# Routed experts of a two-layer network: two sets of two sequences against four sets of one sequence

## The chip, the cores and the metric

The kernel runs on one core of a Trainium2 chip. Its engines work at the same time and meet at semaphores: PE (TensorE, matmuls; PEld is its weight load), DVE (VectorE), ACT (ScalarE), POOL (GpSimd) and SP (SyncE, which here only issues transfers). The metric is the device time of one launch in microseconds. The profile has a clock of its own: its span is a little shorter than the device time of the same execution.

## The reference

Input x is 4 sequences of 1024 tokens of 128 values. The network is twice: layer norm, an attention s, a feed-forward part g, and `x = x + s * silu(g)`. Layer 0 has a differential softmax attention and a feed-forward part with 4-bit weights; layer 1 has a linear attention and a mixture of 8 experts. The change touches the last:

```python
router_logits = x @ wg.T
topk_w, topk_idx = jax.lax.top_k(softmax(router_logits), 2)
topk_w = topk_w / sum(topk_w)
h1, h3 = x @ w1[e].T, x @ w3[e].T          # 256 x 128 weights each, for expert e
y = (silu(h1) * h3) @ w2[e].T
out = sum over the two chosen experts e of topk_w[e] * y[e]
```

Everything is float32. Each token goes to exactly two of the eight experts, so 4096 tokens make 8192 rows of expert work.

## The kernel before

The kernel has phases, each ending in a barrier of all engines at which POOL clears the phase's semaphores (`phase`, lines 80 to 97): setup, projection, softmax attention (about 130 to 472 us of the profile), linear attention with routing (474 to 610 us) and experts (611 to the end).

Softmax attention: SP stages the keys and queries of the next units (line 658), each once the unit two before has been scored. Ahead of that loop it fills the DRAM tensor `slots` with zeros in 26 transfers (line 654), of rows of 129 values (516 bytes).

Linear phase: each engine runs `turn(u)` for the 4 sequences. DVE normalises the tokens (`stat`, `norm`) into `rows`, picks both experts of each token (`first_choice`, from line 1109, to `second_choice`), and after sequences 1 and 3 `place_pairs` (lines 1156 to 1171) gives every pair of token and expert its place in the set's expert-sorted list. A set is two sequences: 4096 pairs, with each expert's part rounded up to tiles of 128, hence `SLOTS` = 39 tiles, 78 in both sets. PE counts ranks for this in `count_ranks`. POOL adds the residual (`add_x`, line 1245), on which the next turn's `stat` waits, and then scatters rows to their places in DRAM with indirect DMAs of 128 rows (line 947): in turns 1 and 2 those of set 0, and after the last turn 6 of set 1 (`SOON`). A row carries a 129th word, the row number at which its result belongs; a second copy of all rows is made for the second choice (line 1047). At the end of the phase POOL waits until these scatters have landed, and SP loads the first tiles.

Expert phase: 13 bodies of 6 tiles (`BODY`), most in hardware loops (line 1527). PE's order for a tile is `up` (line 1790, 512 columns, weights of the tile's expert), the transpose of a later tile (1781), `turn_a` of the tile before (1801) and `down` of the one before that (1812). The expert numbers come as 3-bit digits of one word for each body, loaded into a register (1819); `down` reuses the digits that `up` has worked out. ACT makes the tanh and two copies, DVE the rest of silu, the product (1649) and the copy out of the one bank `ps_y` into `y_out` (1662, two buffers of three tiles). POOL sends each finished tile's 128 rows to their result rows with an indirect DMA (1604), after copying three result row numbers (1599). In its first five bodies POOL also scatters the other 26 parts of set 1 in between. SP loads three tiles at a time.

The results of 512 tokens are then combined, called a hand here: one plain load of 512 KB by SP (1553), weighing by POOL (1610) and DVE (1666) or ACT (1755), sum (1671), tanh, two products by DVE (1676, 1680), the residual added by POOL (1614), and the store (1557). Four of eight hands run among the tiles of set 1, four behind the last tile.

## Time and profile before

| | |
|---|---|
| median of three runs | 825.81 us (822.59 to 826.52) |
| the profiled execution | 824.34 us device time, span 822.6 us |
| last matmul of a tile ends / last copy out of `ps_y` ends | 788.4 / 788.7 us |
| PE, DVE, ACT, POOL busy | 76%, 72%, 58%, 43% of the span |
| indirect DMAs on POOL | 64 of rows, 78 of results |
| TensorE's granted clock, mean | 0.87 of full |

How to read it: the timeline gives start and duration in us, the engine, the source line, the operation, what it writes and reads, and in brackets how long the engine had been idle and what released it. "issue" is a release that the profile shows no cause for. Engine names with a q are the engine's instruction queue: waits, register operations, branches and drains. GB/s is what the core's 16 DMA engines moved.

### The profile page before, as it was taken

How to read it: one execution, taken by the hardware profiler on the slowest of the kernel's cores; microseconds unless marked ns; L12 is line 12 of the kernel's file. 1: busy time of each engine (PE TensorE's matmuls, PEld its weight loads, DVE VectorE, ACT ScalarE, POOL GpSimd, SP SyncE). 2: the span in 40 equal slices, each digit the busy share in tenths (PEclk: the TensorE clock that was granted, in tenths of full speed). 3: DMA queues.
4: the chain of work that ended last, by engine and by line, in shares of the span. 5: the costliest groups of instructions: out<-in, count | busy, mean ns of one | idle time of the engine just before them, and what ended most of it. 6: DMA issues, size and time to landing. Idle time of an engine off the chain costs nothing. (4 is left out here: it accounts for less than half of the span.)

```text
span 822.6 us, 14081 instructions
## 1 busy us (share of the span) xinstructions
PE 629.0 (76%) x4241; PEld 324.2 (39%) x4242; DVE 589.5 (72%) x1424; ACT 480.6 (58%) x828; POOL 356.2 (43%) x506
## 2 busy tenths in 40 slices
PE   1366555999999999999999728877759877998920
PEld 1244332333333333333333216656536544654510
DVE  3899996779797979797977676797625443586734
ACT  2356665899999999999999512223324333444430
POOL 0234353234343434344433211117635777666653
PEclk9776865999999999999999956868759999999965
DMA  4200005940000000000000040012112222334241
GB/s 120 75 14 26 26 1 109 153 94 27 26 25 25 25 25 25 25 25 25 25 27 2 1 154 26 26 32 72 51 50 71 74 77 64 107 89 127 67 134 51
DMA packets 52978, 45.31 MB, mean 55 GB/s; under 512 B 5936, under 2 KB 47216, under 8 KB 52688
## 3 DMA queue, kind: packets, MB, share of 16 engines
q1 hardware_dynamic: 45600, 34.97, 16.5%
q0 software_dynamic: 4544, 9.35, 3.3%
q10 hardware_dynamic: 2800, 0.58, 0.3%
q8 instruction: 16, 0.26, 0.1%
q14 instruction: 18, 0.15, 0.1%
HBM read 15.72 MB, written 16.59 MB: 39 GB/s over the span
## 5 line engine op out<-in xcount | busy, mean ns | idle before, releaser
L733 ACT ACTIVATE attend_prob<-attend_ring 128x1024 f32<-128x1024 f32 (+1 forms) x320 | 280.0, 951 | 17.0 <-PE attend_ring L859 15.0
L682 POOL TENSOR_SCALAR_AFFINE_SELECT attend_prob<-attend_prob 128x256 f32<-128x256 f32 x256 | 117.2, 481 | 144.2 <-ACT attend_prob L733 143.9
L879 PE MATMUL attend_ps_o<-attend_prob,attend_v_slot 128*32 128x512 f32 (+3 forms) x1536 | 157.3, 498 | 0.0
L859 PE MATMUL attend_ring<-attend_qk_slot 32*128 32x512 f16 (+3 forms) x768 | 93.0, 334 | 15.5 <-ACT attend_prob L733 8.8
L1604 POOL DMA_INDIRECT expert_outputs<-expert_y_out,expert_goal_now x78 | 77.1, 988 | 53.1 <-POOL expert_goal_now L1599 20.3
L1790 PE MATMUL expert_ps_h<-w,expert_x_t 128*128 x156 | 89.9, 660 | 0.5 <-ACT expert_x_t L1724 0.5
L1737 ACT ACTIVATE expert_tanh<-expert_ps_h 128x256 f32<-128x256 f32 x78 | 30.0, 385 | 95.2 <-PE expert_ps_h L1790 95.2
L947 POOL DMA_INDIRECT slots<-rows,slot_index x64 | 61.5, 962 | 41.0 <-issue 41.0
L859 PEld LDWEIGHTS attend_ring<-attend_qk_slot 32*128 32x128 f16 x768 | 25.8, 91 | 130.5 <-ACT attend_prob L733 45.5
L1812 PE MATMUL expert_ps_y<-w,expert_hidden_t 128*128 x312 | 53.2, 294 | 14.4 <-DVE expert_y_out L1662 13.5
L1646 DVE SCALAR_TENSOR_TENSOR expert_silu<-expert_tanh,expert_ps_h 128x256 f32<-128x256 f32 x78 | 32.7, 419 | 42.6 <-ACT expert_tanh L1737 42.5
L879 PEld LDWEIGHTS attend_ps_o<-attend_prob,attend_v_slot 128*32 128x32 f32 x1536 | 33.7, 108 | 45.0 <-issue 37.8
L1812 PEld LDWEIGHTS expert_ps_y<-w,expert_hidden_t 128*128 128x128 f32 x312 | 42.2, 196 | 21.8 <-issue 20.4
L396 POOL TENSOR_TENSOR project_parts_k<-project_rotated_k,project_parts_k 128x1024 f16<-128x1024 f32 x8 | 17.1, 2132 | 57.2 <-ACT project_parts_k L438 57.2
L475 PE MATMUL project_ps_qkv<-att_w,project_xn_t 128*128 128x384 f32 x64 | 33.4, 685 | 6.5 <-issue 3.7
L1662 DVE COPY expert_y_out<-expert_ps_y 128x128 f32<-128x128 f32 x78 | 22.3, 286 | 21.3 <-DMA expert_outputs<-expert_y_out,expert_goal_now 16.4
L776 DVE STREAM_TRANSPOSE attend_o_t<-attend_ps_o 128x512 f32<-128x512 f32 x32 | 22.9, 717 | 17.3 <-PE attend_ps_o L879 17.3
L1801 PE MATMUL expert_ps_a<-ident,expert_hidden 128*128 128x128 f32 x156 | 31.2, 283 | 5.4 <-DVE expert_hidden L1649 5.3
L1395 PE MATMUL linear_ps_c<-att_w,linear_xn_turned 128*128 128x384 f32 x64 | 30.2, 606 | 6.2 <-DVE linear_qk L1143 6.2
L1649 DVE TENSOR_TENSOR expert_hidden<-expert_silu,expert_ps_h 128x256 f32<-128x256 f32 x78 | 32.8, 420 | 2.7
L464 PE MATMUL project_ps_turn<-ident,project_parts_q 128*128 128x128 f16 x128 | 16.4, 269 | 23.7 <-ACT qk_parts L407 22.9
L1728 ACT ACTIVATE expert_hidden_t<-expert_ps_a 128x256 f32<-128x256 f32 x78 | 30.3, 389 | 6.2 <-PE expert_ps_a L1801 5.7
(235 smaller groups left out, 1223.0 us busy)
## 6 DMA issues: line engine op xcount, KB each, us to landing
attend_qk_slot<-qk_parts SPq DMA_DIRECT2D x16, 512.0 KB, 2.9
slots<-attend_zeros SPq DMA_DIRECT2D x26, 193.5 KB, 9.5
x_pairs<-slots SPq DMA_DIRECT2D x26, 193.5 KB, 2.6
expert_y_in<-expert_outputs SPq DMA_DIRECT2D x8, 512.0 KB, 4.8
xn_all<-project_xn SPq DMA_DIRECT2D x8, 256.0 KB, 2.3
w<-w_laid SPq DMA_DIRECT2D x1, 2048.0 KB, 7.7
rows<-rows SPq DMA_DIRECT2D x4, 512.0 KB, 3.6
out<-expert_result SPq DMA_DIRECT2D x8, 256.0 KB, 2.4
```

The costliest lines, as they stand in the source:

```text
L475: ins = nc.tensor.matmul(qkv4[:, j, 0:3 * C], xn_t[odd][:, j * P:(j + 1) * P], m.att_w[:, 0:3 * C], start=True, stop=True)
L682: ins = nc.gpsimd.affine_select(out=edge, in_=edge, compare_op=ALU.is_ge, fill=0.0, base=0, pattern=[[0, 2], [1, P]], channel_multiplier=-1)
L733: nc.scalar.activation(probs(k, pair)[:, :, 0:width], scores[:, :, 0:width], ACT.Exp, scale=HD ** -0.5).then_inc(exp_made[u][pair], 1)
L859: ins = nc.tensor.matmul(dst[:, s * QC + at:s * QC + at + cols], qk_slot[slot][rows, T + j * P:T + (j + 1) * P], qk_slot[slot][rows, qc * ...
L879: ins = nc.tensor.matmul(ps_o[RB * s:RB * (s + 1), off:QC], v4[slot][:, j, s], probs(k, s // 2)[:, s % 2, at:at + cols], start=j == 0, sto ...
L947: pool.indirect_dma_start(m.slots, bass.IndirectOffsetOnAxis(m.slot_index[g][c][:, j:j + 1], 0), m.rows[c][:, t * ROW:(t + 1) * ROW], None ...
L1604: pool.indirect_dma_start(m.outputs, bass.IndirectOffsetOnAxis(goal_now[i][:, j:j + 1], 0), y_out[i][:, j * P:(j + 1) * P], None).then_inc ...
L1646: nc.vector.scalar_tensor_tensor(out=silu[c], in0=th[c], scalar=1.0, in1=ps_h[c][:, 0:EI], op0=ALU.add, op1=ALU.mult).then_inc(silu_made[s ...
L1649: nc.vector.tensor_tensor(act_e[c], silu[c], ps_h[c][:, EI:2 * EI], ALU.mult).then_inc(a_made[s], 1)
L1790: nc.tensor.matmul(ps_h[s % 3], x_t[s % 3], m.w13[:, ds(expert * (2 * EI), 2 * EI)], start=True, stop=True).then_inc(h_made[s], 1)
L1801: ins = nc.tensor.transpose(ps_a[s % 2][:, c * P:(c + 1) * P], act_e[s % 3][:, c * P:(c + 1) * P], m.ident)
L1812: ins = nc.tensor.matmul(ps_y[:, 0:P], act_t[s % 2][:, c * P:(c + 1) * P], m.w2[:, ds(expert * EI + c * P, P)], start=c == 0, stop=c == 1)
```

## The change

- A set is one sequence. `SLOTS` is 23 tiles, so there are 92 tiles instead of 78. Rows are scattered to `slots[g]`, one tensor for each sequence, without the 129th word and without the second copy of the rows. `place_pairs` and `count_ranks` run in every turn, on half as many columns as before.
- POOL scatters a sequence's rows in 16 indirect DMAs (8 token tiles by 2 choices) during the next turn of the linear phase, in four quarters of 4, each after a semaphore of PE; the first quarter stands ahead of `add_x(u + 1)`. Sequence 3's 16 scatters stand in the expert phase, one for each tile (`h_made`). The linear phase doesn't wait for landings any more (the semaphores are held over the barrier).
- The expert phase has no loops. PE loads a word of digits for 8 tiles (`learn`), three for each sequence, and works each digit out anew in `up` and in `down`. Inputs come in four transfers for each sequence, of 6, 6, 6 and 5 tiles. Finished tiles are kept in SBUF for a whole sequence (23 tiles) and stored in four plain transfers by SP.
- The rows of a token are then gathered by POOL: 16 indirect DMAs of 128 rows for each sequence, one for each tile of the next sequence from its fifth tile on; those of sequence 3 behind the last tile. Five hands run among the tiles, three behind them; DVE does the second weighing in all.
- In the attention phase SP stages the next two units once ahead of the zero fill, which is now 16 transfers of rows of 512 bytes.

```diff
@@ -38,14 +38,11 @@
 EXPERTS, EI = 8, 256
-SETS, SET = 2, BATCH // 2
-SLOTS = (SET * 2 * T + EXPERTS * (P - 1)) // P
-ROW = C + 1
-BODY = 6
-TRIO = BODY // 2
-BODIES = SETS * SLOTS // BODY
-SOON = 3
-SPARE = BODY * P
+SLOTS = (2 * T + EXPERTS * (P - 1)) // P
+TB = T // P
+PIECES = [(0, 6), (6, 12), (12, 18), (18, SLOTS)]
+WORD = 8
+WORDS = (SLOTS + 1) // WORD
...
-            sp.wait_ge(zero_made, 1)
-            blank = m.slots.rearrange("(a p r) c -> a p r c", p=P, r=TRIO)
-            for a in range(SETS * SLOTS // TRIO):
-                sp.dma_start(blank[a], bcast(zeros, 1, TRIO)).then_inc(slots_blank, 16)
-            with sp.Fori(0, ITER - 1) as it:
+            def stage_qk(it):
                 for slot in range(2):
                     sp.wait_ge(s_made[NU - 1][1], 2 * it + slot + 1)
                     sp.dma_start(qk_slot[slot], m.qk[:, ds((2 * it + slot + 2) * 2 * T, 2 * T)]).then_inc(qk_staged[slot], 16)
+            stage_qk(0)
+            sp.wait_ge(zero_made, 1)
+            for g in range(BATCH):
+                for start, end in PIECES:
+                    blank = m.slots[g][start * P:end * P].rearrange("(p r) c -> p r c", p=P)
+                    sp.dma_start(blank, bcast(zeros, 1, end - start)).then_inc(slots_blank, 16)
+            with sp.Fori(1, ITER - 1) as it:
+                stage_qk(it)
             for slot in range(2):
                 sp.wait_ge(qk_staged[slot], 16 * ITER)
-            sp.wait_ge(slots_blank, 16 * SETS * SLOTS // TRIO)
+            sp.wait_ge(slots_blank, 16 * BATCH * len(PIECES))
         @block.gpsimd
...
+def load_piece(sp, m, g, i):
+    start, end = PIECES[i]
+    src = m.slots[g][start * P:end * P].rearrange("(n p) c -> p n c", p=P)
+    dst = m.x_in[g % 2][:, start * C:end * C].rearrange("p (n c) -> p n c", c=C)
+    return sp.dma_start(dst, src).then_inc(m.x_loaded[g][i], 16)
+def scatter_tokens(pool, m, g, j, c):
+    pool.indirect_dma_start(m.slots[g], bass.IndirectOffsetOnAxis(m.slot_index[g][c][:, j:j + 1], 0),
+                            m.rows[:, (g * TB + j) * C:(g * TB + j + 1) * C], None).then_inc(m.scattered[g], 16)
...
+            for g in range(2):
+                sp.wait_ge(m.scattered[g], 16 * 2 * TB)
+                for i in range(len(PIECES)):
+                    load_piece(sp, m, g, i)
...
                 if heads:
                     head_norm(u + 2)
-                if u % SET == SET - 1:
-                    place_pairs(u // SET)
                 if not tokens:
                     mask_kv(u)
             run(dve, turn)
-            spell_bodies()
...
+                for n in range(start, end):
+                    scatter_tokens(pool, m, g, n // 2, n % 2)
...
             def turn(u, heads=True, tokens=True, result=True):
+                if result:
+                    pool.wait_ge(qkv_made[1], u + 1)
+                    scatter(u - 1, 0, QUARTER)
                 if tokens:
                     add_x(u + 1)
-                if u == SET - 1:
-                    scatter(0, NOW)
-                if u == SET:
-                    scatter(NOW, 2 * TS)
+                if result:
+                    pool.wait_ge(qkv_made[2], u + 1)
+                    scatter(u - 1, QUARTER, 2 * QUARTER)
+                    pool.wait_ge(qkv_made[3], u + 1)
+                    scatter(u - 1, 2 * QUARTER, 3 * QUARTER)
...
+    held = [*m.scattered, *(s for pieces in m.x_loaded for s in pieces)]
+    with phase(nc, "expert", held) as (sb, bank, sem), ExitStack() as ctx:
+        y_out = [x[:, 0:SLOTS * C] for x in (m.v, m.xn)]
...
+        SUM_AT = [(SLOTS + 16, SLOTS + 18, SLOTS + 20), (2 * SLOTS + 1, 2 * SLOTS + 3, 2 * SLOTS + 5)]
+        def hand_at(t, step):
+            for g in range(BATCH - 1):
+                for k in range(HANDS):
+                    if t == g * SLOTS + SUM_AT[k][step] and g * SLOTS + SUM_AT[k][2] < COUNT:
+                        return g, k
+            return None
+        left = [(g, k) for g in range(BATCH) for k in range(HANDS) if g == BATCH - 1 or g * SLOTS + SUM_AT[k][2] >= COUNT]
...
+            def store_y(g, i):
+                start, end = PIECES[i]
+                sp.wait_ge(y_kept, g * SLOTS + end)
+                dst = m.outputs[g][start * P:end * P].rearrange("(n p) c -> p n c", p=P)
+                sp.dma_start(dst, by_tile(y_out[g % 2][:, start * C:end * C])).then_inc(y_stored[g], 16)
+            def store(g, k):
+                sp.wait_ge(res_made[k], g + 1)
+                sp.dma_start(out_v[:, g * TB + k * TT:g * TB + (k + 1) * TT], by_tile(res[k])).then_inc(stored[k], 16)
+            for g in range(BATCH):
+                for i, (start, end) in enumerate(PIECES):
+                    if g + 2 < BATCH:
+                        if i == 0:
+                            sp.wait_ge(m.scattered[g + 2], 16 * 2 * TB)
+                        sp.wait_ge(x_turned, g * SLOTS + end)
+                        load_piece(sp, m, g + 2, i)
+                    store_y(g, i)
+                    if g >= 2 and i == 0:
+                        store(g - 2, 1)
+                if g >= 1:
+                    store(g - 1, 0)
...
+            def scatter(n):
+                pool.wait_ge(h_made, n + 1)
+                pool.sem_inc(paced, 1)
+                scatter_tokens(pool, m, BATCH - 1, n // 2, n % 2)
+            def gather(g, n):
+                j, c = divmod(n, 2)
+                k, t = divmod(j, TT)
+                pool.indirect_dma_start(y_in[g % 2][k][:, (2 * t + c) * C:(2 * t + c + 1) * C], None, m.outputs[g],
+                                        bass.IndirectOffsetOnAxis(m.slot_index[g][c][:, j:j + 1], 0)).then_inc(y_loaded[k], 16)
+            def gather_paced(g, n):
+                t = (g + 1) * SLOTS + PACE + n
+                pool.wait_ge(h_made, t + 1)
+                if n == 0:
+                    pool.wait_ge(y_stored[g], 16 * len(PIECES))
+                    once(pool, summed[0], g - 1)
+                    once(pool, summed[1], g - 1)
+                pool.sem_inc(paced, 1)
+                gather(g, n)
...
+            PACE = 4
+            for n in range(2 * TB):
+                scatter(n)
+            for g in range(BATCH - 1):
+                for n in range(2 * TB):
+                    gather_paced(g, n)
+                    if n == 2 and g >= 1:
+                        add_x(g - 1, 1)
+                    if n == 11:
+                        weigh_first(g, 0)
+                weigh_first(g, 1)
+                add_x(g, 0)
+            add_x(BATCH - 2, 1)
+            pool.wait_ge(y_stored[BATCH - 1], 16 * len(PIECES))
+            pool.sem_inc(paced, 1)
+            for n in range(2 * TB):
+                gather(BATCH - 1, n)
+            for k in range(HANDS):
+                weigh_first(BATCH - 1, k)
+            for k in range(HANDS):
+                add_x(BATCH - 1, k)
...
                 pe.wait_ge(kvo_kept, u + 1)
-                if u % SET == SET - 1:
-                    pe.wait_ge(route[16], u // SET + 1)
+                pe.wait_ge(route[16], u + 1)
...
+            for t in range(COUNT + 2):
+                if t < COUNT:
+                    activate(t)
+                if t >= 2:
+                    keep_y(t - 2)
+                if hand := hand_at(t, 0):
+                    weigh_second(*hand)
+                if hand := hand_at(t, 1):
+                    weighted_sum(*hand)
+                if hand := hand_at(t, 2):
+                    finish(*hand)
+            for i, (g, k) in enumerate(left):
+                if i >= 1 and left[i - 1][0] < g:
+                    finish(*left[i - 1])
+                weigh_second(g, k)
+                weighted_sum(g, k)
+                if i >= 1 and left[i - 1][0] == g:
+                    finish(*left[i - 1])
+            finish(*left[-1])
...
+            known = {}
+            def learn(t):
+                g, s = divmod(t, SLOTS)
+                if s == 0 or (s + 1) % WORD == 0:
+                    w = (s + 1) // WORD
+                    word = pe.value_load(m.words[0:1, g * WORDS + w:g * WORDS + w + 1], min_val=0, max_val=EXPERTS ** (WORD + 2) - 1)
+                    for i in range(2):
+                        known[t - 2 + i] = word, i
+                    for i in range(2 if s else 3, WORD + 2):
+                        known[t - (2 if s else 3) + i] = word, i
+            def expert(t):
+                word, i = known[t]
+                return (word >> (3 * i)) & (EXPERTS - 1)
...
```

## Rows read from the trace of the kernel before

**Rows 1.** Profile page, part 2: busy tenths, 40 slices of 20.6 us.
```profile
POOL 0234353234343434344433211117635777666653
```

**Rows 2.** Timeline of POOL in the experts, then waits of PE (total us, times, longest).
```profile
641.50 0.96 POOL L947 DMA_INDIRECT slots<-rows,slot_index  x1 [0.30 <-issue]
...
646.02 0.98 POOL L1604 DMA_INDIRECT expert_outputs<-expert_y_out,expert_goal_now  x1 [0.84 <-POOL expert_goal_now L1599]
...
PE expert_ps_y L1812 <- DVE expert_y_out L1662: 13.5, 8, 2.5
```

**Rows 3.** Timeline of PE in the experts: start us, us, then the instruction.
```profile
619.67 1.02 PE L1790 MATMUL expert_ps_h<-w,expert_x_t 128*128 x2
...
708.38 1.12 PE L1790 MATMUL expert_ps_h<-w,expert_x_t 128*128 x2
...
710.66 1.12 PE L1790 MATMUL expert_ps_h<-w,expert_x_t 128*128 x2
...
712.39 1.02 PE L1790 MATMUL expert_ps_h<-w,expert_x_t 128*128 x2
...
714.33 1.12 PE L1790 MATMUL expert_ps_h<-w,expert_x_t 128*128 x2
...
783.13 1.12 PE L1790 MATMUL expert_ps_h<-w,expert_x_t 128*128 x2
```

**Rows 4.** PE's queue by source line: ns min/median/max, first and last start.
```profile
L1812 PEldq ALU_OP  x66: 36/36/36, 618.2 to 787.5; - x66
...
L1819 PEldq TENSOR_LOAD <-body_experts x15: 299/305/898, 611.6 to 784.3; - x15
```

**Rows 5.** Timeline of DVE in the linear phase.
```profile
535.77 1.64 DVE L1083 BATCH_NORM_STATS2 linear_stats<-x 128x6 f32<-128x128 f32 x8
...
565.83 1.63 DVE L1083 BATCH_NORM_STATS2 linear_stats<-x 128x6 f32<-128x128 f32 x8
...
576.24 0.23 DVE L1109 COPY linear_logits<-linear_ps_f 128x64 f32<-128x64 f32 x1 [2.00 <-PE linear_ps_f L1382]
...
594.09 0.15 DVE L1156 TENSOR_SCALAR linear_expert_tiles<-linear_ps_b 128x8 f32<-128x8 f32 x1
...
597.22 0.25 DVE L1171 TENSOR_SCALAR slot_index<-linear_slot 128x16 uint32<-128x16 f32 x2
```

**Rows 6.** Timeline of POOL in the linear phase.
```profile
531.40 2.36 POOL L1245 TENSOR_TENSOR x<-x,linear_gated 128x1024 f32<-128x1024 f32 x1 [23.01 <-DVE linear_gated L1077]
...
561.59 2.36 POOL L1245 TENSOR_TENSOR x<-x,linear_gated 128x1024 f32<-128x1024 f32 x1
```

**Rows 7.** Queue instructions by source line, and the timeline across the phase boundary.
```profile
L955 POOLq DRAIN  x1: 3170/3170/3170, 607.1 to 607.1; - x1
...
L1478 POOLq DRAIN  x1: 9880/9880/9880, 811.3 to 811.3; - x1
...
605.58 1.02 ACT L1327 ACTIVATE attn_out<-linear_ps_b 128x1024 f32<-128x1024 f32 x1 [3.67 <-PE linear_ps_b L1437]
...
611.61 0.66 PE L1781 MATMUL expert_ps_x<-ident,x_pairs 128*128 128x128 f32 x2 [6.06 <-PEq L97]
```

**Rows 8.** Timeline of the tail.
```profile
788.44 0.29 DVE L1662 COPY expert_y_out<-expert_ps_y 128x128 f32<-128x128 f32 x1 [1.18 <-PE expert_ps_y L1812]
...
811.38 1.26 POOL L1614 TENSOR_TENSOR expert_result<-expert_result,x 128x512 f32<-128x512 f32 x1 [0.63 <-DVE expert_result L1680]
```

**Rows 9.** Timeline of DVE while results are combined among the tiles.
```profile
737.75 2.06 DVE L1654 TENSOR_TENSOR expert_goal<-x_pairs,expert_spare_row 128x3 uint32 x1
...
747.20 0.69 DVE L1680 SCALAR_TENSOR_TENSOR expert_result<-expert_y_sum,attn_out 128x512 f32<-128x512 f32 x1 [2.28 <-DMA out<-expert_result]
```

**Rows 10.** GB/s in slices of 140 to 160 and 812 to 816, then a staging issue.
```profile
GB/s 167 138 147 158 131 166 151 163 144 135 148 148 150 189 128 154 140 170 130 154 143 159 158 156 154 159 112 180 164 158 170 157 159 133 153 164 151 142 161 129
...
GB/s 282 292 292 282 297 256 98 0 0 0 0 0 0 0 0 36 236 302 287 297 276 302 276 297 246 67 0 0 0 0 0 0 0 0 0 0 0 0 0 0
...
L658 SPq DMA_DIRECT2D attend_qk_slot<-qk_parts x1: 487/487/487, 199.0 to 199.0; - x1
```

More of the change, by code:

```diff
@@ L79, in phase @@
 @contextmanager
-def phase(nc, label):
-    sems = []
+def phase(nc, label, held=()):
+    sems = list(held)
     with ExitStack() as ctx:
@@ new lines, in gate @@
+            def gate(g, k):
+                act.wait_ge(summed[k], g + 1)
+                nc.scalar.activation(ty[k], y_sum[k], ACT.Tanh, scale=0.25).then_inc(ty_made[k], 1)
+            for t in range(2):
+                keep_x(t)
+            nc.scalar.activation(gap_exp, m.gap, ACT.Exp).then_inc(weigh, 1)
+            for t in range(COUNT + 1):
+                if t < COUNT:
+                    act.wait_ge(h_made, t + 1)
+                    nc.scalar.activation(th[t % 3], ps_h[t % 3][:, 0:EI], ACT.Tanh, scale=0.5).then_inc(th_made, 1)
+                if t + 2 < COUNT:
+                    keep_x(t + 2)
+                if t >= 1:
+                    keep_a(t - 1)
+                if hand := hand_at(t - 1, 1):
+                    gate(*hand)
@@ L1771, in _ @@
+            for hand in left:
+                gate(*hand)
         @block.tensor
         def _(pe):
[L1773 to L1791 removed]
@@ L1862, in build @@
+            for t in range(2):
+                turn_x(t)
+            for t in range(COUNT + 2):
+                if t < COUNT:
+                    learn(t)
+                    up(t)
+                if t + 2 < COUNT:
+                    turn_x(t + 2)
+                if 0 <= t - 1 < COUNT:
+                    turn_a(t - 1)
+                if t >= 2:
+                    down(t - 2)
 def build(nc, io, out):
```

535 lines of the change are left out of this document (150 added, 385 removed).

## Prediction

> **What bounds the kernel now.** I read the page's slices first, then the chain of waits, then timelines of single engines. The slices show POOL, idle for most of the kernel, rising to 7 tenths where the experts begin [rows 1]. The timeline of POOL there has no gap that another engine causes: an indirect DMA takes 0.96 us and the next starts 0.30 later, so 1.26 each, and each third result send waits 0.84 for the copy of the row numbers [rows 2]. With 26 scatters of rows among the sends, POOL sets the pace until about 697; PE's longest waits are for the copy out of `ps_y`, which waits until POOL has sent its buffer [rows 2]. After that PE is the bound. The third view is PE's own timeline: two `up` matmuls follow each other by 1.74 us where nothing disturbs (710.66 to 712.39), by 1.94 where the sequencer has to work out a digit for `down` (712.39 to 714.33), and by 2.28 over the end of a body (708.38 to 710.66) [rows 3]. The fourth is the tail: the last copy out of `ps_y` ends at 788.7, the last addition at 812.6, and then POOL drains until 821.2 [rows 7, 8]. So the experts take from 611.6 to 788.7 (177.1 us) and the tail 33.9.
>
> **The linear phase.** DVE runs almost without gaps, so what is added to it is late. `place_pairs` took 3.3 us, from 594.09 to 597.4 [rows 5]; on half the columns I estimate 2.8 (some of its instructions are of fixed cost). Turn 0 gains one in front of the next `first_choice`: +2.8. Turn 1 has a cheaper one (-0.5), but POOL now issues four scatters ahead of `add_x`: the projection ends when the gate does, about 531.4, and 4 x 1.26 puts `add_x` at 536.4 instead of 531.4 [rows 6]. It takes 2.36, so `stat` can start at 538.9 instead of 535.77 [rows 5]; about 0.5 comes back, since a DVE instruction that ran beside `add_x` is now alone: +2.1. Turn 2: `add_x` moves from 561.59 to 564.7 [rows 6], `stat` from 565.83 to 567.1 [rows 5], +1.3, and the added `place_pairs` fills the 2.0 us in which DVE waited for logits at 576.24 [rows 5], +0.8. Turn 3: -0.5. Sum +6.5 (range +2 to +9: nothing forces POOL's first quarter to end ahead of the gate, and PE may hide part of turn 0). The added rank counts lie on PE, which waits for DVE there. The copy of the rows and its wait for landing disappear; they lay beside other work.
>
> **The phase boundary.** Before, the barrier came from POOL: it waited for its last scatters, then drained for 3.17 us from 607.1 [rows 7]. The drain at the end took 8.55 us after the last addition (9.88 less the 1.3 that the addition still ran) [rows 7, 8]. The first phase had 38 indirect DMAs, the second 104: 0.083 and 0.082 us for each. I take the drain to cost 0.083 for each indirect DMA of the phase. In the linear phase there are 48 now, 4.0 us, but the last quarter ends near 606.3 and there is no wait for landing, so POOL is ready at 610.4. ACT, which ended at 606.6 [rows 7], now ends at 613.1, and is last. With the 1.3 us from barrier to first matmul the experts start at 614.4: +2.8. So 3.7 of the 6.5 hide in POOL's drain.
>
> **The tiles.** 14 more, at PE's pace. The scatters of the last sequence and the gathers come one for each tile: 1.26 of POOL for over 1.74 of PE, so POOL stops being the bound. Per tile: 1.735; no end of a body; but every `down` now works out its digit (two ALU operations of 36 ns more [rows 4], behind the transpose that waits for DVE). One such tile cost 0.20 [rows 3]; the tile after it has that much slack more, so the loss alternates, and I take 0.09. The twelve `learn` take the register load of 0.305 and its arithmetic [rows 4], at some 0.3 exposed each, 0.04 per tile. Pace 1.865 (range 1.74 to 1.94). The first three tiles at the low clock took 611.6 to 619.67, 8.1 us, and the last `up` at 783.13 was 5.6 ahead of the last copy [rows 3, 8]; both stay. So 8.1 + 88 x 1.865 + 5.6 = 177.8.
>
> Five hands among the tiles cost DVE 4 x 0.69 = 2.8 us each [rows 9]. DVE is busy some 1.2 of each tile, so single instructions fit and the pair at the end costs 0.3. One in a sequence meets POOL's weighing of the next hand; an instruction of DVE that found POOL at such work took 2.06 instead of 0.15 [rows 9]. I take 1.2 for each of three, 0.3 for the other steps: 5 us (range 1 to 9). The wait of 2.28 for a store [rows 9] goes, because results have a whole sequence to leave. Experts: 182.8, against 177.1 before. The four stores of a sequence and the loads ahead are hidden: each has several tiles of 1.9 us to land in. The last copy ends at 614.4 + 182.8 = 797.2.
>
> **The tail.** DVE must first finish the hand left over from sequence 2: weighing, sum, tanh, two products, 3.6 us, and POOL adds 1.3, so POOL is free 5.0 after the last copy; the last store of tiles lands by then. This wait stands ahead of all sixteen gathers on POOL's queue. They are all exposed: 16 x 1.26 = 20.2. Then the weighing of both hands, sums, products and two additions, about 8.7 by the 0.7 and 1.3 us of such instructions [rows 8, 9], and the drain, 80 x 0.083 = 6.6, and 1.3 to the end: 41.8 against 33.9, +7.9. No gather stands in this trace. From below its price is bounded by 0.49, the issue of a plain transfer on SP [rows 10], from above by 1.82, a send with its 0.84 wait [rows 2]. I take 1.26, because the scatters are the same instruction with the same row list, the other way round. The ends give -12 and +9.
>
> What is weighed against this: in the rows an indirect DMA occupies POOL 1.26 us. The Trainium skill ("DMA: Bandwidth & Descriptors", Anatomy of one DMA) holds that making descriptors is "small, variable" and that most of about 2 us is the receipt of the write, which sixteen gathers in a row would share; by it the gathers would take some 3 us, not 20, and the sum would be 17 less. The two scatters and the send in the rows speak against it.
>
> **The attention phase.** SP now stages two more units first; the fill starts one unit (some 20.5 us) before the staging issued at 199.0 [rows 10], about 179, and that unit's slot is needed at about 219. The fill wrote rows of 516 bytes at about 152 GB/s; the stores of 512-byte pieces in the tail ran at about 290 [rows 10]. 92 x 64 KiB is 6.03 MB: 21 us at 290, done at 200; 40 us at 152, done at 219, and then PE stands. I take 290, the row with the same size of piece, and cost 0. The skill (same page, How a descriptor splits into AXI transactions) counts 16 beats for an aligned 512 bytes and about 20 for 516 off the boundary, which would make it 32 us and just in time; the rows differ by more than that.
>
> **Sum.** Start +2.8, experts +5.7, tail +7.9: span 822.6 + 16.4 = 839.0. The profiled execution had 1.7 around its span: 840.7. Its 824.34 lies 1.5 under the median of the runs, so I predict 841.
>
> **Rivals.**
> - PE alone sets the pace. All of DVE's and the sequencer's additions fit under 1.735 us a tile and the linear phase's under PE's waits: 11.4 for the pace, 5 for the hands, 2.8 for the start less: 821.5, faster. For it: unrolled tiles in body 12 also ran at 1.74. Against: the 1.94 of [rows 3]. It decides from a pace of 1.74, hands included; a half of it gives 831. Chance 0.12.
> - Gathers are cheap, at 0.5 us or as by the skill's rule: 12 to 17 less, 824 to 829, no change. Chance 0.12.
> - Gathers are dear or wait for landings, at 1.8 us or more: the tail +9, and POOL again at 1.8 a tile holds hands back, 3: 853. Against: the rows of both scatters agree at 1.26. Chance 0.11.
> - The fill is in the way of a staging, as above at 152 GB/s: PE stands for up to 8 us, half of it likely: 846. Chance 0.09.
> - The forecast, 831 to 850: chance 0.56.
>
> Within 0.5% of 825.8 (821.7 to 829.9, about what a measurement can tell) I put the second rival and the weak end of the first: 0.16; faster 0.09; slower 0.75. The range, 823 to 855, leaves out the far end of the first rival and what lies above the third.
>
> **What would show it.** Right: the first `up` near 615; POOL at 1.26 for a gather as for a scatter; `up` to `up` at 1.74 and 1.9 by turns; no idle time of PE for `ps_y`; sixteen gathers in a row behind the last copy, and a drain of some 6.6. Wrong: a pace under 1.78 or over 1.95, a gather that isn't 1.26, `add_x` at its old place, a drain that doesn't follow the count, or PE waiting for `attend_qk_slot` near 219.

## The result and the profile after

The changed kernel takes 839.84 us (838.98 to 840.8), the kernel before 825.75: a ratio of 1.0176, with a 95% interval of 1.0153 to 1.02. It is 14 us slower. Its profiled execution took 839.63 us with a span of 837.9; that of before had 822.6. These 15.3 us are what is divided up here.

The three stretches that the prediction speaks of are the linear phase with its boundary, the experts up to the last copy out of `ps_y`, and the tail. The view by windows gives for each its length, busy us and instructions of PE, PEld, DVE, ACT and POOL, the granted clock, the DMA engines' share and GB/s. Before:

```profile
473.90:611.60 137.70, 90.75 (x426) 71.54 (x427) 94.97 (x304) 34.34 (x74) 47.49 (x50) 0.71 0.18 60
611.60:788.70 177.10, 153.93 (x702) 94.17 (x702) 101.94 (x279) 71.11 (x240) 115.15 (x138) 0.95 0.28 83
788.70:822.60 33.90, 0.00 (x0) 0.00 (x0) 12.44 (x13) 7.19 (x20) 12.27 (x10) 0.51 0.35 97
```

After:

```profile
475.30:619.20 143.90, 90.54 (x428) 71.15 (x428) 95.07 (x332) 34.17 (x74) 57.15 (x57) 0.70 0.20 66
619.20:796.60 177.40, 167.36 (x828) 107.73 (x828) 110.86 (x300) 81.02 (x283) 74.39 (x75) 0.99 0.28 80
796.60:837.90 41.30, 0.00 (x0) 0.00 (x0) 8.97 (x13) 1.89 (x3) 21.94 (x21) 0.51 0.20 59
```

The experts take the same 177 us with 14 tiles more: PE's share of the stretch rose from 87% to 94%, POOL's fell from 65% to 42%. The loss lies around them: 6.2 us in the linear phase and its boundary, 7.4 in the tail, and 1.4 ahead of the linear phase. That last part arose ahead of all that the change touches: PE's first matmul that waits for staged queries and keys came at 137.72 instead of 136.50, and ACT's first instruction at 7.26 instead of 6.68, after code that is the same in both kernels. In the ten profiled executions of the changed kernel and its edits it came from 136.3 to 138.3, and the linear phase began from 473.8 to 476.0. So it varies from one execution to the next.

The linear phase and the boundary, from the timelines of POOL, DVE, ACT and PE and, in the one row of a queue, POOL's drain (ns, then its start):

```profile
535.15 1.19 POOL L950 DMA_INDIRECT slots<-rows,slot_index  x1 [25.48 <-PE linear_ps_c L1369]
540.13 2.36 POOL L1225 TENSOR_TENSOR x<-x,linear_gated 128x1024 f32<-128x1024 f32 x1
542.52 1.64 DVE L1069 BATCH_NORM_STATS2 linear_stats<-x 128x6 f32<-128x128 f32 x8 [3.88 <-POOL x L1225]
573.06 1.64 DVE L1069 BATCH_NORM_STATS2 linear_stats<-x 128x6 f32<-128x128 f32 x8 [3.54 <-POOL x L1225]
593.73 0.96 POOL L950 DMA_INDIRECT slots<-rows,slot_index  x1 [3.46 <-PE linear_ps_c L1369]
612.68 0.96 POOL L950 DMA_INDIRECT slots<-rows,slot_index  x1 [0.30 <-issue]
612.70 1.02 ACT L1301 ACTIVATE attn_out<-linear_ps_b 128x1024 f32<-128x1024 f32 x1 [3.87 <-PE linear_ps_b L1410]
L958 POOLq DRAIN  x1: 13232/13232/13232, 604.4 to 604.4; - x1
619.24 0.66 PE L1712 MATMUL expert_ps_x<-ident,x_in 128*128 128x128 f32 x2 [6.58 <-PEq L95]
```

Two things are to be seen against [rows 5 to 7]. DVE now waits for `add_x` twice, 3.88 and 3.54 us. And in the last turn sixteen scatters follow each other without a gap from 593.73 to 613.64, as late as ACT's last instruction (613.72), and then POOL drains. The row of the drain begins when POOL's queue comes to it, with scatters still to be worked off; it ends at 604.4 + 13.23 = 617.6, 4.0 after the last of them. PE waits 6.58 us for that. (It had waited 6.06 at this boundary before [rows 7], then for POOL's landings and its drain of 3.17.)

The experts, PE's timeline around the load of a word of digits, and its queue by source line (L1717 is `up`, L1732 `down`, L1696 the register load of `learn`):

```profile
673.86 1.12 PE L1717 MATMUL expert_ps_h<-w,expert_x_t 128*128 x2
676.18 1.12 PE L1717 MATMUL expert_ps_h<-w,expert_x_t 128*128 x2 [0.42 <-issue]
677.91 1.02 PE L1717 MATMUL expert_ps_h<-w,expert_x_t 128*128 x2
679.82 1.12 PE L1717 MATMUL expert_ps_h<-w,expert_x_t 128*128 x2
681.55 1.02 PE L1717 MATMUL expert_ps_h<-w,expert_x_t 128*128 x2
...
L1696 PEldq TENSOR_LOAD <-expert_words x12: 297/302/499, 619.3 to 777.2; - x12
...
L1717 PEldq ALU_OP  x184: 36/36/41, 620.1 to 790.4; - x184
...
L1717 PEldq FUSED_REGOPS  x92: 46/46/51, 620.3 to 790.5; - x92
...
L1732 PEldq ALU_OP  x33: 32/36/41, 634.1 to 781.2; - x33
```

Steps of 2.32 (a word is loaded), 1.73, 1.91, 1.73: the first is 0.6 over 1.735, the third 0.18. Of the 92 `down` only 22 work out a digit (33 operations: 11 with one, 11 with two); the others find it in the register that `up` filled (the section on the change says that every `down` works it out anew, which is wrong). Beside these operations of 36 ns each `up` has one register operation of 46 ns (FUSED_REGOPS) and each `down` two.

The tail, from the timelines of DVE and POOL and POOL's queue:

```profile
796.35 0.29 DVE L1607 COPY xn_all<-expert_ps_y 128x128 f32<-128x128 f32 x1 [0.99 <-PE expert_ps_y L1732]
800.23 1.26 POOL L1567 TENSOR_TENSOR expert_result<-expert_result,x 128x512 f32<-128x512 f32 x1 [7.07 <-DVE expert_result L1625]
801.63 0.98 POOL L1547 DMA_INDIRECT expert_y_in<-expert_outputs,slot_index  x1
...
820.41 0.94 POOL L1547 DMA_INDIRECT expert_y_in<-expert_outputs,slot_index  x1 [0.30 <-issue]
...
829.04 1.26 POOL L1567 TENSOR_TENSOR expert_result<-expert_result,x 128x512 f32<-128x512 f32 x1 [0.63 <-DVE expert_result L1625]
L1452 POOLq DRAIN  x1: 7917/7917/7917, 829.0 to 829.0; - x1
```

Sixteen gathers fill 801.63 to 821.35, 1.25 us apart; the last addition ends at 830.30 and the drain 6.65 later.

### The profile page after: what moved, and what is told of

Read it like the earlier page. It is cut to its first block and busy times, and to the rows that moved or that the text cites. A ratio compares the mean times of both kernels' runs of the same rounds, so it can differ in the third digit from the quotient of the medians.

```text
span 837.9 us, 13990 instructions
## 1 busy us (share of the span) xinstructions
PE 644.3 (77%) x4369; PEld 337.9 (40%) x4369; DVE 595.0 (71%) x1472; ACT 484.9 (58%) x854; POOL 334.7 (40%) x463
## 5 line engine op out<-in xcount | busy, mean ns | idle before, releaser
L1717 PE MATMUL expert_ps_h<-w,expert_x_t 128*128 x184 | 100.9, 630 | 6.2 <-issue 2.9
L1547 POOL DMA_INDIRECT expert_y_in<-expert_outputs,slot_index x64 | 61.0, 953 | 80.4 <-PE expert_ps_h L1717 61.3
L1676 ACT ACTIVATE expert_tanh<-expert_ps_h 128x256 f32<-128x256 f32 x92 | 35.3, 383 | 90.5 <-PE expert_ps_h L1717 90.5
L1597 DVE SCALAR_TENSOR_TENSOR expert_silu<-expert_tanh,expert_ps_h 128x256 f32<-128x256 f32 x92 | 38.6, 420 | 58.0 <-ACT expert_tanh L1676 57.7
L1732 PE MATMUL expert_ps_y<-w,expert_hidden_t 128*128 x368 | 59.7, 285 | 0.9 <-DVE xn_all L1607 0.8
L1732 PEld LDWEIGHTS expert_ps_y<-w,expert_hidden_t 128*128 128x128 f32 x368 | 48.1, 191 | 5.5 <-issue 4.2
L1600 DVE TENSOR_TENSOR expert_hidden<-expert_silu,expert_ps_h 128x256 f32<-128x256 f32 x92 | 38.7, 421 | 3.1
L1664 ACT ACTIVATE expert_hidden_t<-expert_ps_a 128x256 f32<-128x256 f32 x92 | 36.0, 392 | 3.3 <-PE expert_ps_a L1724 3.2
L1724 PE MATMUL expert_ps_a<-ident,expert_hidden 128*128 128x128 f32 x184 | 35.4, 274 | 2.6 <-DVE expert_hidden L1600 2.6
L1724 PEld LDWEIGHTS expert_ps_a<-ident,expert_hidden 128*128 128x128 f32 x184 | 22.8, 141 | 30.6 <-DVE expert_hidden L1600 23.2
```

The costliest lines, as they stand in the source:

```text
L1547: pool.indirect_dma_start(y_in[g % 2][k][:, (2 * t + c) * C:(2 * t + c + 1) * C], None, m.outputs[g], bass.IndirectOffsetOnAxis(m.slot_ind ...
L1597: nc.vector.scalar_tensor_tensor(out=silu[c], in0=th[c], scalar=1.0, in1=ps_h[c][:, 0:EI], op0=ALU.add, op1=ALU.mult).then_inc(silu_made, 1)
L1600: nc.vector.tensor_tensor(act_e[c], silu[c], ps_h[c][:, EI:2 * EI], ALU.mult).then_inc(a_made, 1)
L1717: nc.tensor.matmul(ps_h[t % 3], x_t[t % 3], m.w13[:, ds(expert(t) * (2 * EI), 2 * EI)], start=True, stop=True).then_inc(h_made, 1)
L1724: ins = nc.tensor.transpose(ps_a[t % 2][:, c * P:(c + 1) * P], act_e[t % 3][:, c * P:(c + 1) * P], m.ident)
L1732: ins = nc.tensor.matmul(ps_y[:, 0:P], act_t[t % 2][:, c * P:(c + 1) * P], m.w2[:, ds(at + c * P, P)], start=c == 0, stop=c == 1)
```

## The experiments

All are edits of the changed kernel, but for one of the kernel before. Its median was 824.62, 823.23 and 824.73 us beside the three groups of runs, so ratios to it are compared; the changed kernel's is 1.0176, and 0.001 of it is 0.8 us. The intervals of the ratios reach 1.7 to 3.4 us to each side.

**Scatters behind `add_x`.**

```diff
-                if result:
-                    pool.wait_ge(qkv_made[1], u + 1)
-                    scatter(u - 1, 0, QUARTER)
                 if tokens:
                     add_x(u + 1)
                 if result:
+                    pool.wait_ge(qkv_made[1], u + 1)
+                    scatter(u - 1, 0, QUARTER)
                     pool.wait_ge(qkv_made[2], u + 1)
```

> The changed kernel (839.8 us) with POOL's first quarter of scatters put behind add_x(u + 1), as the order was before. Theory: add_x is late because four indirect DMAs of 1.26 us stand ahead of it, and DVE waits for it: 3.88 us at the stat of turn 1 and 3.54 us at that of turn 2 in the changed kernel's trace. Then both waits go, every later step of the linear phase comes 7.4 us earlier, the last scatter too (it starts when PE has made its projections), and the time is 832.4. The forecast had put the same step at 3.4 (2.1 and 1.3), which would give 836.4. Rival: PE or the scatters themselves set the turn, DVE's wait only hides another; then the time stays at 839.8.

Measured: 832.09 us, ratio 1.0099 (1.0074 to 1.0125), 6.4 us better by the ratios. The same `stat` in DVE's timeline, and the first matmul of the experts:

```profile
538.68 1.63 DVE L1069 BATCH_NORM_STATS2 linear_stats<-x 128x6 f32<-128x128 f32 x8
565.70 1.63 DVE L1069 BATCH_NORM_STATS2 linear_stats<-x 128x6 f32<-128x128 f32 x8
...
609.53 0.66 PE L1711 MATMUL expert_ps_x<-ident,x_in 128*128 128x128 f32 x2 [6.55 <-PEq L95]
```

Neither `stat` waits any more. From the start of the linear phase to the first expert matmul it is 135.4 us (474.2 to 609.5) against 144.0, while PE still waits 6.55 at the boundary. So the order of two things on POOL's queue cost the whole of DVE's two waits (7.4 in the trace, where the stretch is shorter by 8.6; 6.4 by the ratios), twice what the forecast had put there.

**Sequence 2's scatters in the expert phase.**

```diff
-                if result:
+                if result and tokens:
                     pool.wait_ge(qkv_made[1], u + 1)
...
             def scatter(n):
-                pool.wait_ge(h_made, n + 1)
+                pool.wait_ge(h_made, 2 * n // 3 + 1)
...
-            for n in range(2 * TB):
+            for n in range(4 * TB):
                 scatter(n)
```

> The changed kernel with the sixteen scatters of sequence 2 moved out of the last turn of the linear phase into the expert phase, ahead of those of sequence 3, three for each two tiles. Theory: the experts start late because POOL ends its scatters at 613.64 and then drains for 4.02 us (48 indirect DMAs at 0.084 each). Without the last sixteen ACT is last (613.7), the first expert matmul comes at 615.2 instead of 619.24 (4.0 less), and the drain at the end has 96 indirect DMAs instead of 80 and takes 8.0 instead of 6.7 (1.3 more): 837.1. Rival 1: a drain doesn't follow the number of indirect DMAs of its phase; then the end costs nothing more: 835.8. Rival 2: ACT and the barrier hold the experts back as much as POOL does: no gain at the start, 839.8 to 841.

Measured: 836.25 us, ratio 1.0139 (1.0115 to 1.0163), 3.1 better. PE's first matmul, the last scatter of the linear phase, and both drains:

```profile
615.99 0.66 PE L1713 MATMUL expert_ps_x<-ident,x_in 128*128 128x128 f32 x2 [2.36 <-PEq L95]
590.23 0.96 POOL L950 DMA_INDIRECT slots<-rows,slot_index  x1 [0.30 <-issue]
L958 POOLq DRAIN  x1: 6302/6302/6302, 587.6 to 587.6; - x1
826.70 1.26 POOL L1568 TENSOR_TENSOR expert_result<-expert_result,x 128x512 f32<-128x512 f32 x1 [0.63 <-DVE expert_result L1626]
L1452 POOLq DRAIN  x1: 9222/9222/9222, 826.7 to 826.7; - x1
```

PE's wait falls from 6.58 to 2.36: POOL's scatters and drain were what held the boundary. The drain at the end ends at 835.92, 7.96 after the last addition with 96 indirect DMAs; with 80 it took 6.65. Both halves of the theory hold, and both rivals are out.

**The load of a word behind `up`.**

```diff
+            learn(0)
             for t in range(COUNT + 2):
                 if t < COUNT:
-                    learn(t)
                     up(t)
                 if t + 2 < COUNT:
                     turn_x(t + 2)
+                if t + 1 < COUNT:
+                    learn(t + 1)
```

> The changed kernel with the load of the next word of digits moved from ahead of up(t) to behind the transpose that follows up(t - 1), so that it is done while TensorE works at up's columns. Nothing is left out. Theory: a load of a word costs what it costs because PE's queue is nearly empty there: in the trace of the changed kernel the up after a load comes 0.6 us late and one after it 0.18 late, 0.8 for each of twelve loads; moved, most of it goes: 9 us less, about 831. The forecast's size of it (0.3 each, 3.6 in all) would give 836. Rival: the sequencer's own work sets the pace of those tiles and its place doesn't matter: 839.8.

Measured: 833.26 us, ratio 1.01 (1.0072 to 1.0128), 6.3 better. The same loads, at another place:

```profile
631.83 1.04 PE L1717 MATMUL expert_ps_h<-w,expert_x_t 128*128 x2
633.58 1.12 PE L1717 MATMUL expert_ps_h<-w,expert_x_t 128*128 x2
635.31 1.10 PE L1717 MATMUL expert_ps_h<-w,expert_x_t 128*128 x2
637.22 1.12 PE L1717 MATMUL expert_ps_h<-w,expert_x_t 128*128 x2
```

The 2.41 that stood here (631.39 to 633.80 in the changed kernel) is 1.75; the 1.91 stays, which is why it is 6 and not 9. The experts take 171.3 us. A load costs 0.6 of PE ahead of `up`, and nothing that can be seen behind it, under its columns. That this is because PE's queue is nearly empty ahead of `up` is the theory's reason; the run shows only that the place matters.

**One word in all.**

```diff
-                if s == 0 or (s + 1) % WORD == 0:
+                if t == 0:
...
-                word, i = known[t]
+                word, i = known[t % (WORD - 1)]
```

> The changed kernel with one load of a word of digits in all (the first) instead of twelve; every tile takes its digit from that word. It leaves out the right choice of expert, so its output isn't the reference's; the work per tile and the digit worked out anew in up and in down stay. Theory: the loads are all that the digits cost; working a digit out twice costs nothing. Then the pitch from up to up is 1.73 us with neither the 2.4 nor the 1.9 that come once in eight, the experts lose 11 x 0.8 = 9 us, and the time is 831 (the median of the changed kernel is 839.8). Rival: the 1.9 is the digit that down works out anew (the forecast's reading); then it stays, the loads alone go, 11 x 0.6, and the time is 833.

Measured: 821.76 us, a single run (the kernel before took 823.23 beside it: 16 us better than the changed kernel), the experts 160.9 us. Both theories missed, and the rows say why:

```profile
L1717 PEldq ALU_OP  x14: 36/36/41, 618.7 to 629.6; - x14
L1717 PEldq FUSED_REGOPS  x7: 46/46/51, 618.9 to 629.7; - x7
...
654.56 1.02 PE L1717 MATMUL expert_ps_h<-w,expert_x_t 128*128 x2
656.19 1.02 PE L1717 MATMUL expert_ps_h<-w,expert_x_t 128*128 x2
```

The expectation says that the digits are still worked out; the rows say that they aren't. As the same seven digits come again, their registers are kept, and 14 operations stand where 184 did. The operations of 46 ns went the same way: 7 instead of 92 in `up`, 14 instead of 184 in `down`. So this run left out all register work of most tiles, and with it the step from `up` to `up` went from 1.735 to 1.635 (1.63 and 1.64 by turns). The 0.10 us a tile is the price of all of it, two operations of 36 ns and one of 46 in front of `up` and two of 46 in front of `down`; the run doesn't divide it.

It shows the hands alone, with no load near them: four steps of 2.98, 2.26, 2.98 and 2.26 stand among those of 1.64, 3.9 us in all. At both 2.98, and in the fifth hand at the very end, DVE's last product of a hand runs beside POOL's weighing of the next one and takes 1.41 us; in the other two hands it takes 0.69.

**The digit one tile ahead**, on top of the load behind `up`.

```diff
+            def spell(t):
+                learn(t)
+                word, i = known[t]
+                digits[t] = (word >> (3 * i)) & (EXPERTS - 1)
+                pe.to_reg(digits[t])
...
-                    learn(t + 1)
+                    spell(t + 1)
```

> The changed kernel with the load of a word behind up, as in the run of that name (833.3 us), and with each tile's digit worked out there too, one tile ahead, once; up and down both use that register. Nothing is left out. The run with one word had shown 1.635 us from up to up where no digit was worked out at all, against 1.735. Theory: the two register operations in front of up cost 0.10 us of every tile because PE's queue is nearly empty there, and the two in front of down cost 0.18 once in eight; behind the transpose they lie under up's columns. Then 88 x 0.10 + 11 x 0.18 = 10.8 less: 822.5. Rival: the run with one word was faster because it left the operations out, and wherever they stand the sequencer needs the time: 833.

Measured: 826.89 us, ratio 1.0034 (1.0013 to 1.0055), 5.4 better than with the load alone; 10.8 had been expected. The experts take 164.8 us, and most steps go by turns:

```profile
L1724 PEldq FUSED_REGOPS  x92: 46/46/51, 621.0 to 778.4; - x92
...
679.07 1.02 PE L1724 MATMUL expert_ps_h<-w,expert_x_t 128*128 x2
680.78 1.02 PE L1724 MATMUL expert_ps_h<-w,expert_x_t 128*128 x2
682.41 1.02 PE L1724 MATMUL expert_ps_h<-w,expert_x_t 128*128 x2
```

1.71, 1.63 and so on: half of the tiles gain, and the 1.91 is gone. Place matters, then, and the rival is out. The expectation had taken the whole 0.10 of the run with one word for the two operations of 36 ns. But the operations of 46 ns, which that run had lost too, are all still in front of `up` (92) and `down` (184). They may be why every second tile keeps 1.71; no run moved them.

**Plain loads in the tail.**

```diff
-            pool.wait_ge(y_stored[BATCH - 1], 16 * len(PIECES))
-            for n in range(2 * TB):
-                gather(BATCH - 1, n)
...
+            for k in range(HANDS):
+                src = m.outputs[BATCH - 1][k * 2 * TT * P:(k + 1) * 2 * TT * P].rearrange("(p n) c -> p n c", p=P)
+                sp.dma_start(by_tile(y_in[(BATCH - 1) % 2][k]), src).then_inc(y_plain[k], 16)
```

> The changed kernel with the sixteen gathers of the last sequence replaced by two plain loads of 512 KB on SP, after the last store of tiles has landed. It leaves out the sorting back by token of that sequence, so its output isn't the reference's. Theory: the gathers cost the 19.7 us that POOL takes to issue them one by one and 16 x 0.083 = 1.3 us of the drain behind them; the loads cost some 4 to 5 us. So 839.8 - 19.7 - 1.3 + 5 = 823.8. Rival: most of the gathers' time is the landing of stores and rows, which the loads need as well: 832 or more. If the drain doesn't follow the count: 825.1.

Measured: 819.81 us, ratio 0.9947 (0.9926 to 0.9968), 18.9 better by the ratios, where 16 had been expected. DVE's first weighing of sequence 3, and the end of POOL:

```profile
803.23 0.69 DVE L1614 TENSOR_TENSOR expert_y_in<-expert_y_in,expert_weight 128x512 f32<-128x512 f32 x1 [2.91 <-DMA expert_y_in<-expert_outputs]
811.44 1.26 POOL L1573 TENSOR_TENSOR expert_result<-expert_result,x 128x512 f32<-128x512 f32 x1 [0.63 <-DVE expert_result L1628]
L1452 POOLq DRAIN  x1: 6611/6611/6611, 811.4 to 811.4; - x1
```

The loads land 1.6 after POOL has finished sequence 2's hand (801.65), not 5: most of them lies beside that hand. The drain is 5.35 with 64 indirect DMAs. With 1.6 for the loads the theory's sum gives 820.4; the rival's 832 is out. What the gathers cost in the tail is their issue, one by one.

**The kernel before with plain sends**, 26 instead of 78 indirect ones. Each carries 107 of the 128 rows of its three tiles.

```diff
-                    pool.indirect_dma_start(m.outputs, bass.IndirectOffsetOnAxis(goal_now[i][:, j:j + 1], 0),
-                                            y_out[i][:, j * P:(j + 1) * P], None).then_inc(y_sent[i], 16)
+                dst = m.outputs[ds(b * 642 + (SPARE + i * 321), 321)].rearrange("(p n) c -> p n c", n=TRIO)
+                pool.dma_start(dst, by_tile(y_out[i])[0:107]).then_inc(y_sent[i], 16)
```

> The kernel before (825.8 us) with the three indirect sends of each three result tiles replaced by one plain transfer from POOL to a fixed place, 26 instead of 78; it leaves out the sorting back by token, so its output isn't the reference's. POOL's copy of the row numbers and all its waits stay. Theory: POOL's sends set the pace of the experts until 697 and cost them the difference between 177.1 us and 78 tiles at PE's own pace with few hands, 8.1 + 75 x 1.80 + 5.6 + 6 = 155; and the drain at the end loses 78 x 0.083 = 6.5. Sum 28: 797. That would be why 14 more tiles cost nothing in the changed kernel: they take the place of this wait. Rival: PE, DVE and the hands set the pace of the kernel before; then only the drain goes, and the time is 819.

Measured: 800.62 us, ratio 0.9726 (0.969 to 0.9762). The experts' stretch, and PE's waits in it (us in total, times, longest), to be held against the second window above and against the 13.5 of [rows 2]:

```profile
611.90:769.40 157.50, 148.34 (x702) 91.45 (x702) 100.28 (x279) 70.92 (x240) 53.98 (x86) 0.98 0.31 88
...
PE expert_ps_y L1812 <- DVE expert_y_out L1662: 0.8, 1, 0.8
```

177.1 us become 157.5. POOL's sends cost the experts of the kernel before 19.6 us. The drain at the end lost 4.2, not 6.5: the 26 plain transfers on POOL's queue count in it as well (26 scatters and they make 52, and it took 4.3). The time is 22.6 us better, not 28; the rival's 819 is out.

**The tail in quarters**: gathers no longer behind the hand of sequence 2, a semaphore for each two token tiles, both weighings and the addition by DVE.

```diff
-            add_x(BATCH - 2, 1)
             pool.wait_ge(y_stored[BATCH - 1], 16 * len(PIECES))
...
-            for k in range(HANDS):
-                weigh_first(BATCH - 1, k)
-            for k in range(HANDS):
-                add_x(BATCH - 1, k)
...
+            for q in range(QS):
+                start_part(q)
+                end_part(q)
```

> The changed kernel with another tail, nothing left out: the sixteen gathers no longer wait on POOL's queue behind the additions of sequence 2, they bring the tokens in four quarters with a semaphore each, and DVE does both weighings and the addition of a quarter while POOL gathers the next, so that POOL's drain starts when its last gather is issued. Theory: gathers from about 800 instead of 801.6, the last issued at 819.6; landing 2.4, six operations on half the columns 3.2, the store 2.5, the end 1: the span is 829 instead of 837.9 and the time 831. The drain (819.6 + 6.6) is hidden. Rival: the drain of 6.6 is the time that the last results take to be written, not a work of POOL after its indirect DMAs; then it stays behind the last store, and the time is 836 to 838.

Measured: 829.02 us, ratio 1.0071 (1.0049 to 1.0094), 8.7 better. POOL, DVE and the drain, in a span of 827.0:

```profile
799.04 0.98 POOL L1570 DMA_INDIRECT expert_y_in<-expert_outputs,slot_index  x1 [6.93 <-DMA expert_outputs<-xn_all]
...
817.98 1.06 POOL L1570 DMA_INDIRECT expert_y_in<-expert_outputs,slot_index  x1 [0.30 <-issue]
...
823.41 0.43 DVE L1691 TENSOR_TENSOR expert_result<-expert_result,x 128x256 f32<-128x256 f32 x1
L1452 POOLq DRAIN  x1: 20067/20067/20067, 805.6 to 805.6; - x1
```

The drain ends at 825.67, 6.63 after POOL's last gather and before the last store is written. It runs from POOL's own last work, and beside DVE and the stores; the rival is out. The edit changes several things at once, and the 8.7 aren't divided among them; the gathers also start 1.5 us earlier after the last copy (3.5 instead of 5.0).

**All together.** The four edits (`add_x` first, sequence 2 later, the load behind `up`, the quarters):

> The changed kernel with the four edits together: the scatters behind add_x, those of sequence 2 in the expert phase, the load of a word behind up, and the tail in quarters. Theory: each takes away a cost on the path at another place, so they add up: 7.4 + 3.1 + 6.3 + 8.5 by what is expected or measured of each, less 0 for overlaps (the drain at the end, longer by 1.3 with sequence 2's scatters, is hidden now: 1.3 more). 839.8 - 26.6 = 813, against 825.8 for the kernel before. Rival: with the start earlier the scatters of sequence 2 and 3 and the gathers meet on POOL and DVE waits for a hand: 818 to 822.

Measured: 811.04 us, ratio 0.9856 (0.9814 to 0.9897), 26 us better than the changed kernel where the four alone add up to 24.5, the same within the intervals. And with the digits ahead:

> The kernel with the four edits (811.0 us) and the digits worked out one tile ahead. Nothing is left out. Theory: 10.8 less, as above: 800. Rival: at 1.64 us a tile POOL's scatters and gathers (1.26 each, and the weighing) or DVE become the bound, and half of it comes: 806.

Measured: 805.64 us, ratio 0.9776 (0.9735 to 0.9817): 2.2% faster than the kernel before, with the change's own scheme. That is near the rival's 806, but not for its reason: the steps are the same 1.71 and 1.63 as in the run of that edit alone, and the experts take 164.9 us, as there. Neither POOL nor DVE became the bound.

## Why the prediction was right, and where two of its steps were not

It said 841, the measurement 839.8. Its sum was +16.4 on the span, the trace shows +15.3. (By its own last step, 840.7 with 1.5 for the median, it would have been 842; and half of the 8 us of its fourth rival makes 845, not 846.)

| term | forecast | trace |
|---|---|---|
| start of the experts | +2.8 | +7.6 |
| of it: ahead of the linear phase | 0 | +1.4 |
| of it: linear phase, up to ACT's end | +6.5 | +5.8 |
| of it: hidden in POOL's drain or added by it | -3.7 | +0.5 |
| experts | +5.7 | +0.3 |
| tail | +7.9 | +7.4 |

So two terms were wrong by 5 us each, with opposite signs, and that the sum comes within 1.2 us is luck. Two of its own signs failed: the first `up` came at 620.45, not near 615, and the steps don't go by turns of 1.74 and 1.9, but show one 1.91 for each word. The mechanisms that it named did hold: the price of an indirect DMA and of the drain, `add_x` late, POOL as the old bound, the gathers all exposed.

- **The start of the experts.** The step that failed is "the last quarter ends near 606.3 [...] so POOL is ready at 610.4". No row stood behind it. Sixteen scatters that can't start before PE's second projection of the last turn take 16 x 1.26 = 20.2 us from there: 593.7 + 20.2 = 613.9, as the trace has it. The price of one scatter and of the drain (48 x 0.083 = 4.0, measured 4.0) were right and could be read from the rows; they were put behind the wrong time. The second experiment shows that this is what held PE, and the forecast's own remark that 3.7 us would "hide in POOL's drain" turned round: the drain came out behind ACT's end. Where 3.7 us were to hide there, 0.5 came on top.
- **The linear phase** came to the forecast's size turn by turn: the logits of turns 1 to 3 lie 2.6, 4.8 and 6.5 later from the phase's start, against 2.8, 4.4 and 6.5. (The forecast's own terms add up to 6.0 with the last -0.5, not to the 6.5 that it went on with.) But the first experiment gives back 8.6 us of this stretch where the forecast's step about `add_x` had 3.4, and the phase is then shorter than that of before, 135.4 against 137.7: the split of the sum was less right than the sum. In that run the logits of turns 1 to 3 lie 2.8, 2.1 and 0.3 later than before. The first `place_pairs` costs its 2.8; by turn 3 nearly all of it is made up.
- **The tiles.** The step that failed is "every `down` now works out its digit". Only 22 do, with 0.18 of effect 11 times: 2 us instead of 8. The `learn` were under-sized: 0.63 each and not 0.3, 7.0 instead of 3.6. The reading of [rows 3], that 1.94 stands where a digit is worked out anew, was right; its count wasn't, and no second slow tile follows. With 7.0 for the first three tiles (forecast 8.1) and 6.1 at the end (5.6), 177.4 - 7.0 - 152.7 - 2.0 - 7.0 - 6.1 = 2.6 remain for the hands, where 5 had been put. They are seen at two places only, where a word's load and the pair of hands meet (steps of 3.72 and 3.62, 1.35 and 1.25 over a load's 2.37). That DVE meets POOL's weighing once a sequence was rightly foreseen: DVE's product takes 1.41 instead of 0.69 three times. With the loads out of the way the same hands cost 3.9 us (one word) and 3.6 (the load behind `up`: 3.07, 2.33, 2.94 and 2.18).
- **POOL as the bound of the kernel before** was right and is now measured: 19.6 us. It is the other half of the result: 14 tiles more cost 14 x 1.87 = 26 us at the mean pace of the changed kernel (164.3 us for 88 steps), and 20 of them are what POOL's sends had cost. The other 6 can be read off the steps of the kernel before with plain sends: 143.8 us for 74, 1.94 each, with its ends of bodies (2.28) and its hands, so 0.08 a tile over 74 tiles. The first three tiles (8.1 against 7.0) and the end (5.6 against 6.1) make up the rest.
- **The tail.** The left hand 4.85 (5.0), gathers 19.7 (20.2), hands 8.95 (8.7), drain 6.65 (6.6), end 0.9 (1.3). The price of a gather, bounded from 0.49 to 1.82, is 1.25, as of a scatter. The rule of the Trainium skill that was weighed there ("DMA: Bandwidth & Descriptors", Anatomy of one DMA) would have had the gathers share most of their time. Their landings do overlap: each lands 2.5 us after its issue (median), and the next is issued 1.25 us later. But their issue isn't small here: each takes 0.94 to 0.98 us of POOL and 0.30 to the next, one after the other, and the plain loads in their place gave 18.9 us back.
- **The attention phase**: the fill was issued from 180.3 to 199.4 and moved some 290 GB/s, done before 206 (200 had been forecast, and the slot was needed at 219). From its first matmul behind a staging to the start of the linear phase softmax took 337.4 us before and 337.5 after, and PE waited for no later staging. The rival that it stands in the way of a staging needed 152 GB/s.

The slices of 1 us from 176 to 216, in GB/s:

```profile
GB/s 0 0 8 0 53 381 292 294 281 291 260 302 286 285 287 293 287 290 279 304 272 279 280 300 287 291 291 397 258 0 0 0 0 16 0 0 0 0 0 0
```

What stays open: why with the digits ahead every second tile still takes 1.71 us (the register operations of 46 ns weren't moved), and how the 8.7 us of the tail in quarters divide.

## What to carry to other kernels

Work on a queue is priced by what stands behind it: scatters cost 7 us ahead of `add_x`, 4 us behind a phase's last work, and under 1 us among the expert tiles (178.3 us for that stretch instead of 177.4). Where a forecast holds that an engine is ready at some time, write down the event that starts its last batch and multiply out the batch; that one line would have found the error at the boundary. And count the instructions that a program really has (the profile's count of register operations) before multiplying a price by the number of tiles. When a run is to leave one thing out, count them again in its own trace: the run with one word had lost more than was meant, and the next forecast was built on it.

## What the runs showed of the hardware

- POOL's drain at the end of a phase lasts 0.083 us for each DMA that POOL issued in it, from the end of POOL's last instruction or last wait on (with 38 it followed a wait for landings, 1.5 us after the last scatter): 2.7 us with 32, 3.17 with 38, 4.0 with 48, 4.3 with 52 (26 of them plain), 5.35 with 64, 6.65 with 80, 7.96 with 96, 8.55 with 104. It doesn't wait for another engine, so it is hidden if POOL ends early.
- A register load on PE's queue takes 0.30 us there, with 0.15 of arithmetic behind it, but cost 0.63 us of the pace ahead of `up`. Behind `up`, under its 512 columns, it cost nothing that can be seen. One or two register operations of 36 ns in front of `down` cost 0.18 once for each word; all register operations of a tile together cost 0.10 a tile.
- An indirect DMA of 128 rows of 512 bytes takes 1.25 to 1.26 us of POOL, scatter and gather alike: sixteen in a row took 19.9 and 19.7 us.
- A product of 128x512 on DVE took 1.41 us beside a weighing of 128x512 on POOL, and 0.69 alone.
